# The last batch's first-branch plane stored from ScalarE's queue, the small-piece units placed further back, and GpSimd's stores of sums put first

## The diff under test

Four things are changed.

- In the second part of the list of units, the "34" units stand at places 5, 8 and 11 instead of 3, 7 and 11. This holds for every batch.
- In the last batch, GpSimd's queue stores the first branch's sums and maxima first, and then, once the first unit of the second part has been computed, issues all loads of the "34" inputs.
- In the last batch, the two stores of the first branch's result are issued from ScalarE's queue behind ScalarE's last copy, and the load of Z1F too, once both have landed; SyncE's queue skips these two stores and still waits for them.
- The three stores of the split gate (g1_d) go from SyncE's queue (step 4 of stage two) to ScalarE's queue (step 3).

```diff
--- before.py
+++ after.py
@@ -99,7 +99,7 @@
         low.insert(4 * u + 4, ("34", u))
     high = [("2", u) for u in range(low2, UNITS2)]
     for k, u in enumerate(range(low34, UNITS34)):
-        high.insert(4 * k + 3, ("34", u))
+        high.insert(3 * k + 5, ("34", u))
     high += [("1", 0), ("1", 1)]
     steps = [FIRST + q * (SECOND - FIRST) // len(low) for q in range(len(low))]
     steps += [SECOND + q * (STEPS + FIRST - SECOND) // len(high) for q in range(len(high))]
@@ -501,6 +501,11 @@
                 row = ch % 4 * COLS + ch // 4 * T
                 queue.dma_start(s1_d[e, 1:T + 1, ch * CH:(ch + 1) * CH], CS[row:row + T]).then_inc(up, 16)
 
+        def z1_store(e, u, queue):
+
+            queue.dma_start(z1_d[e, T // 2 * u:T // 2 * (u + 1)].rearrange("t h w -> h t w"),
+                            Z1B[0:H, u, :].rearrange("h (t w) -> h t w", w=W)).then_inc(z1_out[u], 16)
+
         def split_part(dve, e, g, number):
 
             full, rest, parts = G34F, G34Z, G34P[:, g]
@@ -563,8 +568,7 @@
                                                                                     n=2 * N34)
                     sp.dma_start(rows, src.rearrange("p (k n) -> p k n", n=2 * N34)).then_inc(z34_out[u % RING34], 16)
                 else:
-                    sp.dma_start(z1_d[e, T // 2 * u:T // 2 * (u + 1)].rearrange("t h w -> h t w"),
-                                 Z1B[0:H, u, :].rearrange("h (t w) -> h t w", w=W)).then_inc(z1_out[u], 16)
+                    z1_store(e, u, sp)
 
             def units_in(b, i):
 
@@ -649,7 +653,7 @@
                     unit_in(e, kind, u, sp)
                 left = [sum(1 for kind, u in tail if kind == "2" and u >= old["2"] and (u - old["2"]) // 2 == k)
                         for k in range(SLOTS)]
-                for number, (kind, u) in enumerate(tail):
+                for number, (kind, u) in enumerate(tail[:-2]):
                     unit_store(e, first_high + number, kind, u)
                     if kind == "2" and u >= old["2"]:
                         k = (u - old["2"]) // 2
@@ -680,7 +684,6 @@
             sp.wait_ge(cb_up, B * T)
             sp.wait_ge(p1_out, (B - 1) * 16)
             sp.wait_ge(s1_out, (B - 1) * 16 * CHUNKS)
-            sp.dma_start(Z1F, z1_d.rearrange("b t h w -> (b t h w)").rearrange("(p n) -> p n", p=P)).then_inc(z1_in, 16)
 
             def step2(b, i, first, last):
                 n, g, t = at(b, i), i // T, i % T
@@ -694,10 +697,6 @@
                     sp.wait_ge(done, n - 9)
                     sp.dma_start(ot[e, j // T, j % T], slot2(j)).then_inc(y_out[j % SLOTS2], 16)
                 if first and i == 4:
-
-                    sp.wait_ge(g1_split, 1)
-                    for s in range(3):
-                        sp.dma_start(g1_d[s].rearrange("(p n) -> p n", p=P), Z1P[:, s, :]).then_inc(g1_out, 16)
                     for j in range(SLOTS, SLOTS2):
                         sp.dma_start(slot2(j), xt[0, j // T, j % T]).then_inc(y_in[j], 16)
                 if lagged(i, 4, first, last) and not (first and i < 4 + SLOTS2):
@@ -782,10 +781,10 @@
             eng.wait_ge(p34_out[1], B * 16)
             end34 = [(kind, u) for kind, u in tail if kind == "34"]
             eng.wait_ge(unit_mm, (B - 1) * NU + q_of("34", old["34"] - 1) + 1)
-            unit_in(B - 1, *end34[0], eng)
             s1_store(B - 1, eng, s1_end)
             p1_store(B - 1, eng, p1_end)
-            for kind, u in end34[1:]:
+            eng.wait_ge(unit_mm, (B - 1) * NU + first_high + 1)
+            for kind, u in end34:
                 unit_in(B - 1, kind, u, eng)
 
 
@@ -913,6 +912,13 @@
             run(act, step1)
 
 
+            for u in range(2):
+                act.wait_ge(unit_out, B * NU - 1 + u)
+                z1_store(B - 1, u, nc.scalar)
+            act.wait_ge(unit_mm, B * NU)
+            act.wait_ge(z1_out[0], 16 * B)
+            act.wait_ge(z1_out[1], 16 * B)
+            nc.scalar.dma_start(Z1F, z1_d.rearrange("b t h w -> (b t h w)").rearrange("(p n) -> p n", p=P)).then_inc(z1_in, 16)
             act.wait_ge(fin_up, 3)
             nc.scalar.activation(FT[:, 0, :], FV, ACT.Sqrt, bias=EPS).then_inc(fin_sg, 1)
             act.wait_ge(scl_up, 1)
@@ -954,6 +960,11 @@
                             ins = gate(dims(G34F, 2 * r * TEAR + s * W, (1, QO), (TEAR, 2), (QO, ACROSS)),
                                        dims(G34Z, QO * 2 * N34 * r + s * N34, (2 * N34, QO), (ACROSS, 2), (1, ACROSS)), 2 + s)
                     ins.then_inc(g34_up, 1)
+                if first and i == 3:
+
+                    act.wait_ge(g1_split, 1)
+                    for s in range(3):
+                        nc.scalar.dma_start(g1_d[s].rearrange("(p n) -> p n", p=P), Z1P[:, s, :]).then_inc(g1_out, 16)
                 if not last and t in (3, 4):
                     if t == 3:
                         act.wait_ge(z2_in, (e + 1) * 16)
```

## What the kernel has to compute

```python
def _branch(x5, w, g, b, axis):
    y = jnp.moveaxis(x5, axis, 1)
    p = jnp.stack([y.max(axis=1), y.mean(axis=1)], axis=1)
    z = lax.conv_general_dilated(p, w, window_strides=(1, 1, 1), padding=[(1, 1), (1, 1), (1, 1)],
                                 dimension_numbers=('NCDHW', 'OIDHW', 'NCDHW'))
    mu = z.mean()
    var = ((z - mu) ** 2).mean()
    z = (z - mu) * lax.rsqrt(var + EPS) * g + b
    gate = jax.nn.sigmoid(z)
    return x5 * jnp.moveaxis(gate, 1, axis)

def _L0_conv_ref(x, ...):
    x5 = x.reshape(B, T, c, h, w_)
    y1 = _branch(x5, w_str, gamma[0], beta[0], 2)   # over channels: a plane (t, h, w)
    y2 = _branch(x5, w_sr, gamma[1], beta[1], 1)    # over t
    y3 = _branch(x5, w_trh, gamma[2], beta[2], 3)   # over h
    y4 = _branch(x5, w_trw, gamma[3], beta[3], 4)   # over w
    return (0.25 * (y1 + y2 + y3 + y4)).reshape(bn, c, h, w_)

x = x + _L0_conv_ref(_gn(x), ...)                   # _gn: group norm, 32 groups
```

## The kernel as it stood

| | value |
|---|---|
| time, median of 3 runs | 3434.16 us (3425.02 to 3444.11) |
| time of the profiled execution, and its span | 3423.12 us, 3421.3 us |
| busy share: PE, DVE, ACT, POOL | 80%, 89%, 71%, 43% |
| DMA, mean over the span | 263 GB/s |
| chain that ended last, by engine | POOL 30%, issue 23%, DMA 18%, ACT 8%, DVE 7%, PE 3%, SPq 3% |

### One profiled run, no edit

The page is one execution under the profiler, slowest core; times in us unless marked ns, Lnnn a source line. Parts: engine busy times, 40 slices in busy tenths (PEclk is TensorE's granted clock), DMA queues, the critical chain, the costliest instruction groups (busy, mean ns, idle before and its releaser), DMA issues.

```text
span 3421.3 us, 46702 instructions
## 1 busy us (share of the span) xinstructions
PE 2751.1 (80%) x12388; PEld 1758.5 (51%) x12388; DVE 3050.4 (89%) x2850; ACT 2438.8 (71%) x6285; POOL 1484.0 (43%) x1297
## 2 busy tenths in 40 slices
PE   6788998999999899999999899447666666665665
PEld 4566765676676676676676575233332222322232
DVE  6999999999999899899899899239999888887888
ACT  4677777677676686776786777127887788776777
POOL 2698666676676586676676676300000000000000
PEclk8889999999999999999999999778888888888788
DMA  3256676766675675776775774688999999999998
GB/s 129 96 198 206 196 237 200 210 219 215 200 235 185 208 235 167 233 241 178 230 223 186 219 239 147 153 250 351 424 411 412 405 391 392 394 392 387 373 383 361
DMA packets 231872, 899.24 MB, mean 263 GB/s; under 512 B 80281, under 2 KB 141885, under 8 KB 176117
## 3 DMA queue, kind: packets, MB, share of 16 engines
q1 hardware_dynamic: 229109, 890.97, 74.4%
q0 software_dynamic: 1712, 2.79, 0.5%
q10 hardware_dynamic: 768, 2.41, 0.2%
HBM read 575.64 MB, written 320.43 MB: 262 GB/s over the span
## 4 chain that ended last, share of the span: by engine, by line
POOL 30%; issue 23%; DMA 18%; ACT 8%; DVE 7%; PE 3%; SPq 3%; POOLq 1%; ACTq 0%; DVEq 0%
POOL S L746 10%; DMA S<-z_d 9%; DMA out<-S 6%; POOL S L759 6%; POOL S L755 5%; ACT S L946 3%; POOL S L752 3%; POOL S L774 3%; POOL S L769 2%; ACT S L971 2%; ACT S L921 2%; PE PS L1359 2%; DVE S L1199 2%; SPq L476 2%; DVE S L1123 1%
## 5 line engine op out<-in xcount | busy, mean ns | idle before, releaser
L1359 PE MATMUL PS<-S 112*128 112x448 bf16 (+1 forms) x2688 | 698.4, 419 | 386.9 <-DVE S L1199 380.3
L1253 PE MATMUL PS<-S 120*128 120x392 f32 (+3 forms) x2304 | 746.4, 476 | 77.1 <-DMA S<-p_d 77.0
L1278 PE MATMUL PS<-S 128*128 128x224 f32 x3584 | 750.6, 370 | 68.6 <-DMA S<-x 52.0
L1278 PEld LDWEIGHTS PS<-S 128*128 128x128 f32 x3584 | 707.4, 200 | 90.5 <-issue 52.7
L746 POOL TENSOR_TENSOR S<-S 128x2240 f32<-128x2240 f32 x96 | 476.2, 4960 | 499.8 <-DVE S L1086 498.0
L1359 PEld LDWEIGHTS PS<-S 112*128 112x128 bf16 (+1 forms) x2688 | 280.1, 112 | 752.5 <-DVE S L1199 438.3
L1253 PEld LDWEIGHTS PS<-S 120*128 120x128 f32 x2304 | 434.2, 194 | 304.8 <-issue 300.6
L851 ACT ACTIVATE S<-S 128x56 bf16<-128x56 f32 x2048 | 487.2, 246 | 5.8 <-issue 5.8
L1204 DVE SCALAR_TENSOR_TENSOR S<-S 128x3136 f32<-128x3136 f32 x128 | 446.0, 3485 | 44.3 <-ACT S L946 40.1
L1199 DVE TENSOR_TENSOR S<-PS,S 128x1344 f32<-128x1344 f32 (+1 forms) x384 | 455.2, 1239 | 15.4 <-PE PS L1359 15.4
L1095 DVE TENSOR_REDUCE S<-S 128x28 f32<-128x1568 f32 x256 | 442.4, 1768 | 0.0
(11 more groups left out here) (116 smaller groups left out, 2874.1 us busy)
## 6 DMA issues: line engine op xcount, KB each, us to landing
S<-x SPq DMA_DIRECT2D x256, 1568.0 KB, 11.3
out<-S SPq DMA_DIRECT2D x128, 1568.0 KB, 17.1
S<-p_d SPq DMA_DIRECT2D x768, 122.5 KB
p_d<-S SPq DMA_DIRECT2D x16, 3360.0 KB, 10.6
z_d<-S SPq DMA_DIRECT2D x128, 196.0 KB, 9.4
S<-z_d SPq DMA_DIRECT2D x16, 1568.0 KB, 22.3
S<-p_d SPq DMA_DIRECT2D x174, 140.0 KB
p_d<-S SPq DMA_DIRECT2D x16, 1344.0 KB, 14.1
```

The lines of the kernel that those rows point to most:

```text
L1253: last = nc.tensor.matmul(dst, band_[:, tap, :], src, start=(number == 0), stop=(number == TAPS - 1), skip_group_check=True)
L1278: ins = nc.tensor.matmul(PS[:, HSUM, 0:HB], IDN, V[:, i % SLOTS, ch * HB:(ch + 1) * HB], start=(ch == 0), stop=(ch == HW // HB - 1))
L1359: ins = nc.tensor.matmul(dst, GT[0:k, j % 2, s, :], SELR[0:k, j % ROWS, cols], start=(s == 0), stop=(s == 2))
```

## On the chip

Run time went up by 0.93%.

The changed kernel takes 3462.39 us (median of 6 runs, 3445.47 to 3477.83) against 3429.27 us before (median of 6, 3418.63 to 3444.11). The ratio is 1.0093, 95% interval 1.0071 to 1.0114: slower, by 33 us between the medians. The profiled execution of the changed kernel, 3477.83 us, was the slowest of its six, so its span shows more than the typical loss.

A forecast was written before the change was run, and what follows sets the result against it. The prediction took SyncE's queue and the DMA behind it to set the end between the stages. Of a gate 10 us sooner it expected 7 us to arrive: 3434 - 7 = 3427 us, range 3411 to 3440 us.

The forecast's parts named there:

- the same units sit in the same number of steps, so I take 0 there: Batches other than the last: the new order of units was taken to change the time by 0.
- the one that it gave, for 3444 us: Last batch: "34" inputs arrive after TensorE wants them and early x loads delay the gate's store and rows, together 10 us lost.
- ScalarE's queue stores the first branch's plane sooner, so that its gate starts 10 us sooner: Between the stages: store issued at about 2261.5 instead of 2268.56 us, gate starting at about 2275 instead of 2285.5 us.
- the gates of the third and fourth branch, between this gate and the store of the split in ScalarE's order, hold part of the gain back: Between the stages: these gates take 3.85 us, and their input waits behind SyncE's last stores, landing only 3 to 5 us sooner.
- 5 to 8 us come off the start of stage two: Start of stage two: the part of the gate's 10 us that arrives, say 7 us.
- the first branch's inputs land no earlier, so that the reordering brings little: Between the stages: matmuls are packed and the same bytes stand ahead of these inputs on SyncE's queue, so little gain.
- the small-piece ("34") inputs, issued later and together, arrive after TensorE wants them: Last batch: part of the strongest way to a longer time, 10 us lost together with early x loads, for 3444 us.

## Review

### Why the prediction was wrong

The forecast was no change within half a per cent, 7 us faster at the likeliest; measured were 33 us more, an outcome to which it gave a chance of 0.08.

**The step that failed: "the same units sit in the same number of steps, so I take 0 there".** The prediction counted units per step and took the price of the new order in the seven batches ahead of the last as nothing. It did not ask which buffer each load of the new order needs and what stands behind it on the queue. None of its ways to a longer time named this either: the one that it gave, for 3444 us, lay in the last batch. This new order in the earlier batches is the main cause of the measured loss: with the order of units changed and nothing else, the kernel took 25.8 us more (ratio 1.0092, 1.0059 to 1.0124), with stage one (pooling and convolving) 28.1 us longer. In the new order step 5 of each batch has two second-branch ("2") units, loaded during step 4, and the input buffer of the second one is released only by matmuls of step 4. SyncE's queue stood at this load, 15.95 us for the twelve issues of the step's two loads, where 9.7 us were enough for the step's loads before, and the stores of the last results, behind it in program order, started 7.8 us later relative to the trace's zero (628.64 against 620.80 us, of which 1.6 us is the step's own later start). ScalarE waits for these stores to land before it may copy the next result. Per batch the three intervals between the steps 4 to 7 grew by 2.64, 0.93 and 0.40 us, 4.0 us together, and 4.0 times the seven batches is the 28 us.

Two things show that the price comes from stores held behind the waiting load, and not from two such units in one step. With the same order and the stores issued ahead of the loads, the time was that of before (ratio 1.0002, 0.9987 to 1.0018), while the same edit on the order of before changed nothing (0.9994, 0.9978 to 1.0010). And with the first small-piece ("34") unit of the second part of the list moved one place back instead of two, so that the step loads only one second-branch unit and its buffer is free, the time was that of before too (1.0000, 0.9985 to 1.0014).

**That ScalarE's queue stores the first branch's plane sooner, so that its gate starts 10 us sooner: right in kind, smaller in size.** From the end of ScalarE's last copy of a unit to the gate it was 24.1 us before, 17.1 us in the changed kernel and 18.0 us with everything but the order: 6 to 7 us sooner. The store landed 8.9 us after the copy's end in the changed kernel, at the edge of the 6 to 9 us that were estimated, and the load back took 8.1 us instead of 4.4 us, above the 5 to 7 us estimated.

**That the gates of the third and fourth branch, between this gate and the store of the split in ScalarE's order, hold part of the gain back: no cost seen.** From the start of the first branch's gate to the issue of the split's store it was 8.7 us before and 8.7 us in the changed kernel. There VectorE finished the split at 2317.50 us, ScalarE was done with the gates ahead of the store at 2316.34 us, and the store was issued at 2317.53 us. The load of their input was issued 18.3 us behind the end of ScalarE's last copy, against 20.1 us before: 1.8 us sooner, not the 3 to 5 us taken.

**That 5 to 8 us come off the start of stage two: wrong, and the prediction had named why in its way to a longer time.** It said that x loads issued early could delay the gate's store. They did: SyncE, no longer held by the split, issued four x loads of 1568 KB each 6.7 us ahead of the store's first issue, and the store (1.2 MB) took 17.8 us to land instead of 3.9 us. From the last pooled store to the first gate matmul it became 151.5 us instead of 145.4 us. With everything but the order the kernel took 5 us more than before (ratio 1.0015, 1.0001 to 1.0029); with that and the x loads held back until the split's store had landed, it took 10.6 us less than before (0.9964, 0.9952 to 0.9976). So the early x loads cost some 15 us, and without them the change with the old order of units gains more than the 7 us forecast. The Trainium skill states in "DMA: Bandwidth & Descriptors", section "Issuing engines are not separate DMA queues", that transfers started from different engines run on the same 16 DMA engines and interleave. The trace agrees: the store from ScalarE's queue took 17.8 us with four x loads of SyncE's queue ahead of it, while the 16 DMA engines were all busy (2318 to 2336 us, 415 GB/s), and 3.6 us (2292.92 to 2296.48 us, last issue to the landing) where they came later.

**That the first branch's inputs land no earlier, so that the reordering brings little: right, for the last batch.** From the last pooled store to the end of the first branch's two units it was 100.7 us before (2160.28 to 2261.01 us) and 103.0 us in the changed kernel (2188.30 to 2291.33 us). With everything but the order it was 97.7 us; that is within what single profiles differ by.

**That the small-piece ("34") inputs, issued later and together, arrive after TensorE wants them: no cost seen.** In the changed kernel TensorE waited 5.0 us for pooled inputs at 2260.46 us, which the order of before did not have at that place, but from the last pooled store to the gate matmuls its waits for pooled inputs sum to 29.0 us, against 29.6 us before. The effect of GpSimd's order was not tried by itself.

The two parts add up: 25.8 us for the order and 5.0 us for the rest are 30.8 us, and 33.1 us were measured between the medians. What stays open is why the changed kernel's one profiled execution has 21 us more in stage two; the kernel before and six others with the same steady code in stage two have 1113 to 1122 us there. In that execution the DMA engines moved 386 GB/s in the middle of stage two, against 393 to 397 GB/s in the other seven profiles, which is enough for the difference; why they were slower is not known, and it is not laid to the change.

### What to carry to other kernels

A queue that issues both loads and stores is a chain of its own: before reordering work, write down for each load which buffer it needs, which instruction releases it, and what stands behind it on the queue. Here a load whose buffer was released by work of the current step cost 4.0 us a batch while it stood ahead of stores that another engine waited for; with the stores ahead of it, it cost nothing. And a wait that is taken out of a queue's program releases what stood behind it: here four large loads of no urgency, issued first, delayed a small store on the path by some 14 us, though it came from another queue.

### What was not expected of the hardware

A small store from another queue was not served ahead of a backlog. In the changed kernel 1.2 MB from ScalarE's queue took 17.8 us to land with four x loads (6.4 MB) issued 6.7 us before it on SyncE's queue; from 2318 to 2336 us the DMA engines were all busy and moved 415 GB/s. At that rate the x loads and the store need some 18 us, by an estimate from these numbers. The last x load landed by 2333.7 us, the store at 2336.2 us, 25 us after the first of the x loads was issued; two loads of z_d (2.1 MB), issued at 2325.5 us, were under way beside it. With the old order of units and the x loads issued behind it, the same store took 3.6 us.
